# Opening loads, projection order, and the layer-1 weight traffic of a two-layer attention kernel

### What is the reference?

```python
def layer0(x, attn_bias, mask, g_in, null_attn_bias, null_kv, Wq, Wkv, Wo, g_out):
    xn = layernorm(x, g_in)
    q = heads(xn @ Wq) * 64 ** -0.5
    k, v = split(xn @ Wkv)                       # one key/value head
    k, v = prepend(null_kv[0], k), prepend(null_kv[1], v)
    sim = einsum('bhid,bjd->bhij', q, k) + prepend(null_attn_bias, attn_bias)
    sim = where(causal or masked, -max, sim)
    return layernorm(heads_back(softmax(sim) @ v) @ Wo, g_out)

def layer1(x, mask, g_norm, Wq, Wkv, q_scale, k_scale, null_kv, null_attn_bias, w0..b2, Wout, g_out):
    # as layer 0, but q = l2norm(q) * q_scale, k = l2norm(k) * k_scale, sim * 8, and
    # bias[h, i, j] = net(i - j)[h], net = linear, ln, silu, linear, ln, silu, linear
    ...

x = x + layer0(x, ...)
x = x + layer1(x, ...)
```

### What was edited?

- Opening: the load of x[1] and of the mask move to ScalarE's queue; x[2] gets a place of its own (`x_out`) and is loaded right behind the weights, x[3] goes into `x_in` ahead of the output weights. The key/value weights have their own semaphores, come second, are split second, and keys and values are projected behind the first query group instead of behind the second. The first two score groups now stand ahead of query groups 2 and 3, and GpSimd's opening work is reordered.
- Middle of layer 0: the table is stored at item 15 instead of 16. The raw layer-1 query weights, all loaded at item 16 before, are loaded one part each at items 17, 19 and 21 (the key/value weights with the last).
- End of layer 0: the loads of layer 1's bias, all at item 30 before, are made in two halves at items 27 and 29. The query weights are brought back at the end of the last `pair` (item 29's place) instead of inside the step of item 30.

```diff
-RAW_Q, SPLIT, RAW_O, SPLIT_O = 16, 18, 25, 26
+RAW_Q, SPLIT, RAW_O, SPLIT_O, RAW_B = 17, 18, 25, 26, 27
...
-            return (x_res[:, :], 1) if is_item(m, 0, 1) else (x_in[:, :], 0)
+            if is_item(m, 0, 1):
+                return x_res[:, :], 1
+            return (x_out if is_item(m, 0, 2) else x_in[:, :]), 0
...
+            elif is_item(m, 0, 2):
+                e.wait_ge(x2_loaded, 16)
             else:
-                wait(e, x_loaded, m, 0 if is_item(m, 0, 0) else -1, by=16)
+                wait(e, x_loaded, m, 0 if is_item(m, 0, 0) else -2, by=16)
...
         @block.sync
         def _(e):
-            def load_wq(layer):
-                for p, (first, n) in enumerate(PARTS):
-                    cols = slice(first * DH, (first + n) * DH)
-                    e.dma_start(wq_raw[:, :, cols], wq[layer][:, cols].rearrange("(c p) n -> p c n", p=P))\
-                        .then_inc(wq_loaded[p], 16)
+            def load_wq(layer, p):
+                first, n = PARTS[p]
+                cols = slice(first * DH, (first + n) * DH)
+                e.dma_start(wq_raw[:, :, cols], wq[layer][:, cols].rearrange("(c p) n -> p c n", p=P))\
+                    .then_inc(wq_loaded[p], 16)
+
+            def load_wkv(layer):
                 e.dma_start(wq_raw[:, :, INNER:QKV], wkv[layer].rearrange("(c p) n -> p c n", p=P))\
-                    .then_inc(wq_loaded[2], 16)
+                    .then_inc(wkv_loaded, 16)
...
-            def load_bias1():
+            def load_bias1(pair):
 
                 line, head = 2 * P - 1, 2 * P * P
-                for pair in range(2):
-                    low, up = low_and_up(1, pair)
-                    for dst, first, keys in ((low, HALF, P), (up, 0, HALF)):
-                        for k in range(2):
-                            shifted = bass.AP(table.tensor, (2 * pair + k) * head + first * line + P - 1,
-                                              [[line, HALF], [HG * head, G], [1, keys]])
-                            e.dma_start(dst[:, :, k, :], shifted).then_inc(bias1_loaded, 16)
+                low, up = low_and_up(1, pair)
+                for dst, first, keys in ((low, HALF, P), (up, 0, HALF)):
+                    for k in range(2):
+                        shifted = bass.AP(table.tensor, (2 * pair + k) * head + first * line + P - 1,
+                                          [[line, HALF], [HG * head, G], [1, keys]])
+                        e.dma_start(dst[:, :, k, :], shifted).then_inc(bias1_loaded, 16)
...
-                if is_item(m, 0, RAW_Q):
+                if is_item(m, 0, RAW_Q - 2):
                     e.wait_ge(net_step, TABLE)
                     e.dma_start(table, table_sb.unsqueeze(1).broadcast_to([H, P, 2 * P])).then_inc(table_stored, 16)
-                    load_wq(1)
+                for p in range(3):
+                    if is_item(m, 0, RAW_Q + 2 * p):
+                        load_wq(1, p)
+                if is_item(m, 0, RAW_Q + 4):
+                    load_wkv(1)
                 if is_item(m, 0, RAW_O):
                     e.wait_ge(batch_stored, 32 * 6)
                     load_wo(1)
-                if is_item(m, 0, B - 2):
-                    e.wait_ge(table_stored, 16)
-                    load_bias1()
+                for k in range(2):
+                    if is_item(m, 0, RAW_B + 2 * k):
+                        e.wait_ge(table_stored, 16)
+                        load_bias1(k)
...
             load_x((0, 0))
-            e.dma_start(x_res[:, :], x[1]).then_inc(x1_loaded, 16)
-            load_wq(0)
-            load_mask(0)
-            load_bias0(0)
+            load_wq(0, 0)
+            load_wkv(0)
+            for p in (1, 2):
+                load_wq(0, p)
+            e.dma_start(x_out, x[2]).then_inc(x2_loaded, 16)
+            for pair_rows in range(2):
+                load_bias0(pair_rows)
             wait(e, xn_ready, (0, 0))
-            load_x((0, 2))
-            load_bias0(1)
+            load_x((0, 3))
             for p in range(3):
                 e.wait_ge(wq_ready[p], KC)
+            e.wait_ge(wkv_ready, KC)
             load_wo(0)
-            wait(e, xn_ready, (0, 2))
-            load_x((0, 3))
...
                 on(1, second_nulls)
                 on(1, normalise, 3)
+                for p in range(3):
+                    on(3, bring_back, "q", p)
                 inverse_deviations(event + 1)
...
                 on(0, normalise, 0)
-                on(1, bring_back, "q", 0)
                 new(norms, 0)
                 new(norms, 1)
                 on(0, normalise, 1)
                 new(norms, 2)
                 on(0, normalise, 2)
-                on(1, bring_back, "q", 1)
-                on(1, bring_back, "q", 2)
                 on(-1, bring_back, "o", 0)
...
             causal_masks()
+            load_null_bias()
+            never_seen()
             inverse_deviations(1)
             load_small()
-            inverse_deviations(2)
-            never_seen()
             e.wait_ge(null_bias_loaded, 16 * LAYERS)
             place_nulls(0)
+            inverse_deviations(2)
             mask_bias0(0)
             masked_bias((0, 0), 0)
             mask_bias0(1)
             masked_bias((0, 0), 1)
-            inverse_deviations(3)
             mask_bias0(2)
             mask_bias0(3)
+            inverse_deviations(3)
             masked_bias((0, 0), 2)
...
             load_g_in(0)
+            e.dma_start(x_res[:, :], x[1]).then_inc(x1_loaded, 16)
...
+            rows_of_mask = mask0.rearrange("(a b) s -> a b s", a=1)
+            e.dma_start(mask[:, 0, :, :], rows_of_mask.broadcast_to([P, B, P])).then_inc(mask_loaded[0], 16)
...
+            def weights(columns, loaded, ready):
+
+                e.wait_ge(loaded, 16)
+                e.wait_ge(g_in_loaded[0], 16)
+                for c in range(KC):
+                    e.activation(wq_h[:, c, columns], wq_raw[:, c, columns], ACT.Copy, scale=g_in_sb[:, 0, c:c + 1])\
+                        .then_inc(ready, 1)
+
+            def query_weights(p):
 
                 first, n = PARTS[p]
-                lo, hi = first * DH, QKV if p == 2 else (first + n) * DH
-                e.wait_ge(wq_loaded[p], 16 * WQ_LOADS[p])
-                e.wait_ge(g_in_loaded[layer], 16)
-                for c in range(KC):
-                    e.activation(wq_h[:, c, lo:hi], wq_raw[:, c, lo:hi], ACT.Copy, scale=g_in_sb[:, layer, c:c + 1])\
-                        .then_inc(wq_h_ready[p], 1)
+                weights(slice(first * DH, (first + n) * DH), wq_loaded[p], wq_h_ready[p])
+
+            def key_weights():
+
+                weights(slice(INNER, QKV), wkv_loaded, wkv_h_ready)
...
                 on(0, exps, 0)
                 if is_item(at(0), 0, 0):
                     split_group(at(0), 2)
+                    on(0, exps, 1)
                     split_group(at(0), 3)
                     split_xt(at(2))
-                on(-1, split_ot, 1)
-                on(3, split_xt)
-                on(0, exps, 1)
+                    on(3, split_xt)
+                else:
+                    on(-1, split_ot, 1)
+                    on(3, split_xt)
+                    on(0, exps, 1)
...
-            project_weights(0, 0)
+            query_weights(0)
             split_xt(first)
             split_xt(second)
-            project_weights(0, 1)
-            project_weights(0, 2)
+            key_weights()
+            query_weights(1)
             split_group(first, 0)
-            split_group(first, 1)
             split_keys(first)
             copy_values(first)
+            query_weights(2)
+            split_group(first, 1)
...
                 on(0, maxima, 0)
+                on(0, scores, 1)
+                on(0, maxima, 1)
                 if is_item(at(0), 0, 0):
                     split_group(at(0), 2)
                     values_back(at(0))
+                on(0, sums, 0)
+                on(0, scores, 2)
+                if is_item(at(0), 0, 0):
                     split_group(at(0), 3)
                     split_xt(at(2))
-                on(0, scores, 1)
-                on(0, maxima, 1)
-                on(0, sums, 0)
-                on(0, scores, 2)
                 on(3, split_xt)
...
-            project_weights(0, 0)
+            query_weights(0)
             split_xt(first)
             split_xt(second)
+            first_null()
+            null_key(0, slice(0, 2))
+            key_weights()
             x_stats((0, 2))
             means_variances(2, [(0, 2)], [])
-            project_weights(0, 1)
+            query_weights(1)
+            split_group(first, 0)
             ln_apply((0, 2))
-            project_weights(0, 2)
-            first_null()
-            null_key(0, slice(0, 2))
+            split_keys(first)
             take_mask(first)
-            split_group(first, 0)
-            split_keys(first)
+            query_weights(2)
             split_group(first, 1)
...
```

(52 more changed lines are left out.)

### Where does the old version spend its time?

The page is one execution under the profiler, slowest core; times in us unless marked ns, Lnnn a source line. Parts: engine busy times, 40 slices in busy tenths (PEclk is TensorE's granted clock), DMA queues, the critical chain, the costliest instruction groups (busy, mean ns, idle before and its releaser), DMA issues.

```text
span 1318.1 us, 28679 instructions
## 1 busy us (share of the span) xinstructions
PE 1259.4 (96%) x8456; PEld 1165.3 (88%) x8456; DVE 1116.5 (85%) x2868; ACT 824.0 (63%) x3150; POOL 805.5 (61%) x1382
## 2 busy tenths in 40 slices
PE   4899999999969999999899999999999999999997
PEld 3898998998968999999789999999999999999996
DVE  5779988998857888888779989989989989999986
ACT  3666656656645676676556676676676676676673
POOL 5554445454436766467667667666667667667673
PEclk8999999999998999999899999999999999999999
DMA  7221111101080221422723110110110110110111
GB/s 180 105 82 38 36 49 49 49 29 45 25 184 32 90 79 67 137 81 105 215 67 146 46 48 25 46 48 24 48 48 24 48 48 24 48 48 24 48 33 41
DMA packets 52220, 85.99 MB, mean 65 GB/s; under 512 B 7888, under 2 KB 22256, under 8 KB 51616
## 3 DMA queue, kind: packets, MB, share of 16 engines
q1 hardware_dynamic: 47168, 75.81, 18.4%
q0 software_dynamic: 4128, 9.03, 2.2%
q10 hardware_dynamic: 832, 0.04, 0.0%
HBM read 57.07 MB, written 27.79 MB: 64 GB/s over the span
## 4 chain that ended last, share of the span: by engine, by line
PE 82%; DVE 6%; DMA 4%; SPq 3%; issue 2%; POOL 1%; ACT 1%; POOLq 0%; DVEq 0%; ACTq 0%
PE bank_y L1768 25%; PE bank_q L1686 16%; PE bank_s L1588 12%; PE bank_o L1588 9%; PE bank_q L1588 9%; PE bank_p L1733 6%; PE bank_t L1629 2%; DMA x_in<-in_x 2%; PE bank_t L1701 2%; SPq L418 1%; PE bank_t L1588 1%; DMA wq_l<-wq_store 1%; DVE v_l L1357 1%; ACT p_raw L960 1%; DVE ot_l L1399 1%
## 5 line engine op out<-in xcount | busy, mean ns | idle before, releaser
L960 ACT ACTIVATE p_raw<-s_sb,neg_m 128x130 f32<-128x130 f32 (+1 forms) x1024 | 371.8, 366 | 173.4 <-DVE neg_m L1383 168.6
L739 POOL TENSOR_TENSOR p_sb<-p_raw,rden 128x256 f32<-128x256 f32 x256 | 158.9, 621 | 227.7 <-DVE rden L1389 227.5
L1768 PE MATMUL bank_y<-wo_h,ot_h 128*128 128x512 f32 x512 | 219.9, 430 | 1.0 <-DVE ot_l L1399 1.0
L729 POOL TENSOR_TENSOR bias_g<-bias,mask_row 128x260 f32<-128x260 f32 x256 | 178.8, 699 | 63.7 <-DVE s_sb L1376 61.0
L1768 PE MATMUL bank_y<-wo_l,ot_h 128*128 128x512 f32 x512 | 204.9, 400 | 0.0
L1768 PE MATMUL bank_y<-wo_h,ot_l 128*128 128x512 f32 x512 | 204.1, 399 | 0.0
L960 ACT ACTIVATION_READ_ACCUMULATOR p_raw<-s_sb,neg_m 128x1 f32 x1024 | 193.0, 188 | 0.0
L1393 DVE TENSOR_TENSOR pt_l<-bank_p,pt_h 128x384 fp32r<-128x384 f32 x256 | 141.0, 551 | 46.2 <-ACT pt_h L967 46.2
L967 ACT ACTIVATE pt_h<-bank_p 128x384 fp32r<-128x384 f32 x256 | 123.4, 482 | 56.6 <-PE bank_p L1733 56.2
L1588 PE MATMUL bank_q<-xt_h,wq_h 128*128 128x256 f32 x512 | 151.0, 295 | 2.5 <-DVE xt_l L1264 2.5
L1588 PE MATMUL bank_s<-kt_h,qt_h 128*128 128x260 f32 (+1 forms) x512 | 143.2, 280 | 5.2 <-DVE qt_l L1270 2.8
(11 more groups left out here) (163 smaller groups left out, 3691.8 us busy)
## 6 DMA issues: line engine op xcount, KB each, us to landing
x_res<-in_x SPq DMA_DIRECT2D x33, 256.0 KB, 2.9
x_mid<-y_out SPq DMA_DIRECT2D x32, 256.0 KB, 2.1
x_in<-x_mid SPq DMA_DIRECT2D x32, 256.0 KB, 2.7
x_res<-x_mid SPq DMA_DIRECT2D x32, 256.0 KB, 2.7
out_x<-y_out SPq DMA_DIRECT2D x32, 256.0 KB, 2.1
x_in<-in_x SPq DMA_DIRECT2D x31, 256.0 KB, 3.2
wq_raw<-in_L_cond_Wq SPq DMA_DIRECT2D x4, 768.0 KB, 14.7
wq_store<-w_sb SPq DMA_DIRECT2D x6, 384.0 KB, 3.9
```

What stands on the lines that cost most here:

```text
L729: e.tensor_tensor(low_blocks(to), low_blocks(of), mask_row[:, :].unsqueeze(1).broadcast_to([P, 2, LOW]), ALU.add)
L739: e.tensor_tensor(to[:, 0:2 * P].rearrange("p (e j) -> p e j", e=2), low_blocks(of)[:, :, 2:LOW], r[:, 0:2, :].broadcast_to([P, 2, P]), AL ...
L960: last = e.activation(p_raw[:, g % 2, lo:hi], s_sb[:, g % 2, lo:hi], ACT.Exp, bias=neg_m[:, h:h + 1], accum_out=esum[:, h:h + 1])
L1768: last = e.matmul(bank_y[:, :], a[:, c, :], b[:, c, :], start=(c == 0 and k == 0), stop=(c == OC - 1 and k == 2))
```

### What were the times without the change?

| | |
|---|---|
| time before, median of 3 (lowest to highest) | 1317.13 us (1316.88 to 1318.69) |
| profiled execution, its time / its span | 1319.96 / 1318.1 us |
| busy: PE, DVE, ACT, POOL | 1259.4, 1116.5, 824.0, 805.5 us |
| PE busy in 0:10, 10:20, 20:30, 30:40, 40:50 us | 1.94, 5.39, 5.45, 8.17, 6.60 us |
| granted TensorE clock there | 1.00, 1.00, 0.66, 1.00, 0.83 |
| PE busy / clock in 320:600 | 265.44 of 280 us / 0.98 |
| PE busy / clock in 620:640, 640:660, 660:680 | 16.95 / 0.89, 17.07 / 0.94, 18.10 / 0.91 |
| PE busy in 720:900 and in 900:1200 | 180.00 and 300.00 us |
| DMA in 640:660 | 336 GB/s |
| usual piece of six matmuls of L1768 in the chain | 1.40 us |

### Did it help?

New time over old: 0.9782, so faster.

| | before | changed |
|---|---|---|
| median of 4 runs (lowest to highest) | 1317.91 us (1316.88 to 1319.82) | 1289.58 us (1288.43 to 1291.43) |
| ratio, 95% interval | | 0.9782 (0.9765 to 0.98) |
| span of the profiled execution | 1318.1 us | 1287.4 us |

A forecast was written before the change was run, and what follows sets the result against it. TensorE, busy 1259.4 of 1318.1 us, was taken to set the end, so only its idle places could pay: middle 14, opening 9 and passage 3.5 us sum to 26.5, giving 1290.6, stated as 1291 us, range 1284 to 1302.

The forecast's parts named there:

- the three places: Middle of layer 0, opening, and passage between the layers: TensorE stands still there, and the gains add up to 26.5 us.
- The middle: Middle of layer 0: spreading the table and weight loads removes the whole 12.4 us wait and about 1.5 us slow clock: 14 us.
- The step that did not believe the named releaser: Middle of layer 0: the row names v_raw, but an x_in transfer landing at 396.7 us ends that stretch of the chain.
- The opening: Start of the kernel: early loads and key projection give back 6.7 us, plus 2 us of later idle time; estimate 9 us.
- The first 8.0 us: Opening: the first 8 us stay.
- the wait for the third x: Opening: early loads and projecting keys in that gap give back TensorE's 6.7 us wait.
- the later idle time: Opening, 30 to 50 us: TensorE's further idle time is 5.2 us, of which 2 us is taken as gain.
- VectorE's splits would now limit the opening: Opening: after the change VectorE's splits are the limit; no size given.
- The passage: Between the layers: earlier start and moved bias loads remove the 3.9 us wait for weights brought back; 3.5 us taken.
- The feared return: Passage between the layers: GpSimd issues six transfers ahead of item 30's bias, which may return some of the gain; unsized.
- The other side: Pairs 14 to 20: x waits of 6 us in three pairs, GpSimd stall 8 us; 1317 us; same 0.03, slower 0.02.

### Why was the prediction right, and where its terms were off?

The change saves 28.3 us (1317.9 to 1289.6; 26.5 were forecast), because TensorE, which has no idle time from 720 to 1200 us, stood still in three places, and each of them was ended by a transfer that was asked for too late. The parts put in alone took 1303.2 (middle) and 1310.1 (opening) and 1312.9 us (passage), against 1320.0 for the kernel before beside them. In the profiled executions they are worth 15.1, 9.9 to 10.2 and 6.7 us. That the three places are independent and add up was right. The total came out within 2 us in part by luck: the passage was forecast at half its size, and in the opening two losses that were not foreseen were made up for by a gain that was put too low.

- **The middle, forecast at 14 us, measured at 15.1.** The step that did not believe the named releaser was right: the trace puts TensorE's 12.4 us wait down to v_raw, while the chain shows an x load that landed at 396.7 us. In the old order SyncE issued the 2 MB table and then four weight loads, and these four issues took 20.6 us, so an x whose buffer was free at about 372 us was requested at 388.8. With the middle part alone the wait was gone. Over the same 597 matmuls TensorE's idle time fell by 12.4 us, as forecast, and its busy time by 2.8 us as the granted clock rose from 0.93 to 1.00; the forecast had 1.5 us for this. The forecast laid the wait to the whole lot, table and weights. It is the table: with the table one item earlier, and the four weight loads still in one lot, their issues took 2.4 us and the kernel 1304.5 us, and this stretch took 83.01 us, where it took 83.04 with the loads split and 98.16 before. Splitting the weights over three steps brought nothing measurable. And delaying table and weights together by one item, behind the next x load, gave only 6.8 us: the wait for x was gone, but ScalarE stood 12.1 us for the first weight part, which landed 24.6 us after its issue.
- On the order of transfers the Trainium skill, page "DMA: Bandwidth & Descriptors", section "Queues, rings and completion order", says that each DMA engine consumes the descriptors of a queue in ring order. The trace agrees: the weights ran at 330 to 412 GB/s only once the table, at 103 GB/s, had drained.
- **The opening, forecast at 9 us, measured at 9.9.** The size was right, steps of it were not. The first 8.0 us were forecast to stay; the wait became 9.6 us, since x[1], now issued from ScalarE's queue beside the weights, landed 5.7 us after its issue instead of 4.0. And the wait for the third x did not vanish, it fell from 6.7 to 1.5 us. What made up for both was the clock and the later idle time, of which the forecast had taken 2 us: up to the same point of the work (50 us before, 40 us after), TensorE's idle time fell by 6.8 us (22.5 to 15.6), and its busy time by 3.2 us (27.5 to 24.4) for almost the same number of matmuls (173 and 172 in the records), as the granted clock no longer fell to 0.66 and 0.83 there. The forecast also said that VectorE's splits would now limit the opening. The chain has something else: layer 0's bias, which lands at 22.1 us, GpSimd's masking of it, and behind that the inverse deviation of the fourth x at 29.4 us. The third x has little slack either: with its load alone put behind the bias loads it landed 4.9 us later and the kernel took 1294.6 us, 5 us more, a part of it at a granted clock of 0.72. Which of the other edits of the opening gave what was not tried.
- The Trainium skill, page "DMA: Bandwidth & Descriptors", section "Issuing engines are not separate DMA queues", states that transfers issued by different engines run on the same 16 DMA engines and interleave, so a second issuer saves only issue time. The 1.7 us that x[1] lost on ScalarE's queue fits that, but no run moved this load alone.
- **The passage, forecast at 3.5 us, measured at 6.7.** This term was about half of what it should have been. The 3.9 us wait for the weights brought back is gone, as forecast, and over the same 255 matmuls TensorE's idle time fell by 3.7 us. But the sum left out the slow clock behind the wait, which it had counted in the middle: the busy time fell by 3.0 us as the granted clock rose from 0.90 to 0.96. In the old trace the first twelve projection matmuls behind the wait took 3.02 us where 2.11 is usual, the next six of the output 2.32 instead of 1.40. The feared return did not come: GpSimd's six issues now stand from 601.8 to 606.4 us, ahead of the bias of item 30, and TensorE's longest wait for GpSimd's `p_sb` is 3.1 us, as before. Whether the earlier way back of the weights or the earlier bias loads give this was not tried.
- **The other side**, x loads still held up in pairs 14 to 20: with the table alone in its step and some 27 us until the next x load is issued, no such wait exists; TensorE is busy for 238.9 of 240 us from 320 to 560 us.

### What carries over to other kernels?

When one engine is busy nearly all the time, look for the few places where it is not, and ask of each what transfer ended it and what stood ahead of that transfer on its queue; the releaser that the trace names may only be the last semaphore of several. A slow transfer belongs where nothing behind it is due before it has drained, and moving it alone may do the whole work: count both who waits behind it for the next input and who waits for the bulk data itself. To a wait taken away on TensorE add the matmuls behind it that ran at the lower clock: that was 2.8 us behind a wait of 12.4, and 3.0 us behind 3.7 us of idle time.

### What did the runs show of the hardware?

A store of 2 MB from 16 partitions, each row written 128 times over in 1 KB pieces, ran at about 103 GB/s with the DMA engines over 80% busy, a quarter to a third of the 330 to 412 GB/s of the weight loads behind it. While it drained, the issue of one load of 512 or 768 KB behind it on the same queue took 5.0 to 8.1 us of SyncE's time, where it took 0.43 to 0.51 us with the table stored one step earlier, and up to 1.7 us at other places of the runs; so a slow transfer also keeps the issuing engine, and with it the loads that stand behind in its program. Whether the 16 source partitions or the short pieces make it slow was not separated.
